# Scores of a batch in nine visits with three units in product banks, and down products with the tokens streaming in float32r

## The diff under test

The scores of a batch are visited nine times: seven times two units and twice three. Units 16 and 19 go to two of the three product banks. The order of the gate, up and projection products in the sections moves accordingly. The hidden values are split into a high and a low part on VectorE; the choice of the experts is multiplied into the gate's silu ahead of the up product (in iteration 1 into both parts, the low ones on GpSimd). The down weights are split once, in iteration 1. The down products and the product with wo keep the weights in TensorE and stream all 512 tokens, so the output has the features on the partitions; VectorE transposes it in 32x32 blocks, and the residual and the result are moved in pieces that undo the rest of the turn. The padded values have 10 columns a head instead of 32, and the buffers of the routing share room with the split hidden values.

```diff
+VCOLS = 10
+BLOCK = 32
+PIECES = D // BLOCK
-SECTIONS = SLOTS // 2
+FIRST_SECTIONS = tuple((u, u + 1) for u in range(0, SLOTS, 2))
+SECTIONS = FIRST_SECTIONS[:7] + ((14, 15, 16), (17, 18, 19))
+WIDE_UNITS = (16, 19)
...
+        def unit_bank(b, u):
+            if isinstance(b, int) and b == 0:
+                return ps_s[:, u % 2, :]
+            return ps_pair if u in WIDE_UNITS else ps_s[:, (u - u // 17) % 2, :]
...
-        def rows_of(t, b):
-            return t[bass.ds(b, 1)].rearrange("a (c p) d -> p (a c) d", p=P)
+        def piece_of(t, b, c):
+            return t[bass.ds(b, 1)].rearrange("a (t p) (c d) -> c p (a t) d", p=BLOCK, d=BLOCK)[c]
+        def rows_of_piece(t, c):
+            return t[c * BLOCK:(c + 1) * BLOCK].rearrange("p (t d) -> p t d", d=BLOCK)
...
-                    sp.dma_start(xres[:], rows_of(x, f)).then_inc(xres_in, 16)
+                    for c in range(PIECES):
+                        sp.dma_start(rows_of_piece(xres, c), piece_of(x, f, c)).then_inc(xres_in, 16)
...
-                    sp.dma_start(rows_of(out, f), y[:]).then_inc(y_out, 16)
+                    for c in range(PIECES):
+                        sp.dma_start(piece_of(out, f, c), rows_of_piece(y, c)).then_inc(y_out, 16)
...
-            def hidden(b, j):
+            def mask_gate(b, j):
+                if j == 0:
+                    dve.wait_ge(chosen_in, b * 32 + 32)
+                dve.wait_ge(silu_ready, b * TILES + j + 1)
+                nc.vector.tensor_tensor(sil[:, j % 2, :], sil[:, j % 2, :], chosen[:, j, :],
+                                        ALU.mult).then_inc(hid_masked, 1)
+                dve.wait_ge(hid_masked, b * (TILES - 1) + j + 1)
+            def hidden(b, j, masked):
+                if masked:
+                    mask_gate(b, j)
+                else:
+                    dve.wait_ge(silu_ready, b * TILES + j + 1)
                 dve.wait_ge(up_ps, b * TILES + j + 1)
-                dve.wait_ge(silu_ready, b * TILES + j + 1)
+                nc.vector.tensor_tensor(sil[:, j % 2, :], B_U[j][:], sil[:, j % 2, :], ALU.mult).then_inc(hid_ready, 1)
+                dve.wait_ge(hid_ready, b * TILES + j + 1)
                 if j == 0 and not (isinstance(b, int) and b == 0):
                     dve.wait_ge(out_ps, b)
-                nc.vector.tensor_tensor(hid[:, j, :], B_U[j][:], sil[:, j % 2, :], ALU.mult).then_inc(hid_ready, 1)
+                nc.vector.tensor_scalar(hid_hi[:, j, :], sil[:, j % 2, :], 1.0, None, ALU.mult).then_inc(hid_hi_ready, 1)
+                dve.wait_ge(hid_hi_ready, b * TILES + j + 1)
+                nc.vector.tensor_tensor(hid_lo[:, j, :], sil[:, j % 2, :], hid_hi[:, j, :].bitcast(fp32),
+                                        ALU.subtract).then_inc(hid_lo_ready, 1)
...
-                    nc.vector.tensor_tensor(y[:], B_OUT[:].rearrange("p (c d) -> p c d", d=D), xres[:],
-                                            ALU.add).then_inc(y_ready, 1)
+                    nc.vector.transpose(y[:], B_OUT[:]).then_inc(y_turned, 1)
+                    dve.wait_ge(xres_in, f * (16 * PIECES) + 16 * PIECES)
+                    dve.wait_ge(y_turned, f + 1)
+                    nc.vector.tensor_tensor(y[:], y[:], xres[:], ALU.add).then_inc(y_ready, 1)
...
+                elif u == WIDE_UNITS[0]:
+                    if isinstance(b, int) and b == NB - 1:
+                        pe.wait_ge(hid_ready, (b - 1) * TILES + TILES)
+                    else:
+                        pe.wait_ge(qk_lo_ready, (b + 1) * 4 + 4)
...
-            def down(b, c, j):
-                tok = slice(c * P, (c + 1) * P)
-                nc.tensor.matmul(B_OUT[:, tok], hid[:, j, tok], wd_s[:, j, :], start=(c == 0 and j == 0),
-                                 stop=False, skip_group_check=True)
+            def down(b, j):
+                pe.wait_ge(hid_lo_ready, b * TILES + j + 1)
+                for n, (w, h) in enumerate(((wd_hi, hid_hi), (wd_lo, hid_hi), (wd_hi, hid_lo))):
+                    nc.tensor.matmul(B_OUT[:], w[:, j, :], h[:, j, :], start=(j == 0 and n == 0), stop=False,
+                                     skip_group_check=True)
             def attention_out(b):
                 pe.wait_ge(att_ready, b + 1)
-                for c in range(NC):
-                    tok = slice(c * P, (c + 1) * P)
-                    last = nc.tensor.matmul(B_OUT[:, tok], att[:, tok], wo_s[:], start=False, stop=(c == NC - 1),
-                                            skip_group_check=True)
-                last.then_inc(out_ps, 1)
+                nc.tensor.matmul(B_OUT[:], wo_s[:], att[:], start=False, stop=True,
+                                 skip_group_check=True).then_inc(out_ps, 1)
...
                     elif k == 3:
+                        if attend:
+                            weighted(i, 0)
                         gates(2)
                         ups(2)
+                    elif k == 4:
                         gates(3)
                         ups(3)
-                    elif k == 4:
-                        if attend:
-                            weighted(i, 0)
-                    elif k == 5:
                         gates(4)
                         ups(4)
+                    elif k == 5:
                         if project:
                             projection(0)
                             projection(1)
+                            projection(2)
                     elif k == 6:
+                        if project:
+                            projection(3)
                         if attend:
                             weighted(i, 1)
...
                     elif k == 7:
-                        if project:
-                            projection(2)
-                            projection(3)
                         downs(0)
-                    elif k == 8:
                         downs(1)
                         downs(2)
                         downs(3)
-                    elif k == 9:
+                    elif k == 8:
+                        downs(4)
                         attention_out(f)
                         if attend:
                             weighted(i, 2)
```

More of the change, by code:

```diff
@@ L110, in moe_attention_program, with scratch_sb @@
         per_e, wmean = sb("per_e", [P, 2, E]), sb("wmean", [P, 2, E])
-        score, one2, rt = (hid[:, n, :].rearrange("p (c e) -> p c e", e=E) for n in (0, 3, 4))
-        one1 = y[:].rearrange("p c d -> p (c d)").rearrange("p (c e) -> p c e", e=E)
+        with ExitStack() as scratch_ctx:
+            def scratch_sb(name, shape):
+                return scratch_ctx.enter_context(nc.sbuf_tensor(name, shape, fp32))[:]
+            score = scratch_sb("score", [P, NT, E])
+            logit = scratch_sb("logit", [P, NT, E])
+            stat = scratch_sb("stat", [P, NT * E])[:, 0:NT * 6].rearrange("p (c n) -> p c n", n=6)
+            one2 = scratch_sb("one2", [P, NT, E])
+            sel = scratch_sb("sel", [P, NB, E, NC])
+            scratch_sb("room", [P, 3, S])
+            rt = scratch_sb("rt", [P, NT, E])
+            one1 = scratch_sb("one1", [P, NT, E])
+        hid_hi, hid_lo = sb("hid_hi", [P, TILES, S], fp32r), sb("hid_lo", [P, TILES, S], fp32r)
+        wd_raw = att[:].rearrange("p (t d) -> p t d", d=D)
         xn = [t[:].rearrange("p (c d) -> p c d", d=D) for t in (num, cum, rec, att)]
@@ L119, in moe_attention_program @@
         ps_av = ctx.enter_context(nc.psum_tensor("ps_av", [P, S], fp32))
-        ps_x = [ctx.enter_context(nc.psum_tensor(f"ps_x{n}", [P, S], fp32)) for n in range(3)]
+        ps_three = ctx.enter_context(nc.psum_tensor("ps_x", [P, 3, S], fp32))
+        ps_x = [ps_three[:, n, :] for n in range(3)]
+        ps_pair = ps_three[:, 0:2, :].rearrange("p a s -> p (a s)")
         (B_VT, B_G0, B_U0, B_G1, B_V, B_U1, B_G2, B_U2, B_G3, B_U3, B_G4, B_U4,
@@ L140, in moe_attention_program @@
             "scores_e", "route_step", "per_e_ready", "wmean_ps", "wd_ready"))
+        wd_in, wd_hi_ready, wd_lo_ready = (sem(n) for n in ("wd_in", "wd_hi_ready", "wd_lo_ready"))
+        hid_hi_ready, hid_lo_ready, lo_masked, y_turned = (sem(n) for n in (
+            "hid_hi_ready", "hid_lo_ready", "lo_masked", "y_turned"))
         consts, const_step, w_split, w_split_hi, sel_ready = (sem(n) for n in (
@@ L257, in iteration @@
                     sp.sem_inc(turns, 1)
+                    if isinstance(i, int) and i == 1:
+                        sp.wait_ge(lo_masked, TILES - 1)
                     load_chosen(i)
@@ L272, in _ @@
             x_load(4)
-            for dst, src in ((wo_s[:], w_o), (wd_s[:], w_down)):
-                sp.dma_start(dst, src).then_inc(late_in, 16)
+            sp.dma_start(wo_s[:], w_o).then_inc(late_in, 16)
             iteration(0, True, False, True)
@@ L348, in _, with mask_low_part @@
                     split_x(0, xa_hi, xa_lo, xa_hi_ready, xa_ready, 1)
+            def mask_low_part(j):
+                if j == 0:
+                    pool.wait_ge(chosen_in, 32)
```

(113 more changed lines are left out.)

69 lines of the change are left out of this document (31 added, 38 removed).

## The computation

```python
xn = layernorm(x)
# attention, 16 heads, 16 features each: feature map [1, q/2, (q x q)/(sqrt2*4)]
qk = tril(einsum('bhsd,bhtd->bhst', fm(xn @ Wq), fm(xn @ Wk)))
att = (qk @ (xn @ Wv)) / (denom + 1e-9)
# experts
topw, topi = top_k(sigmoid(xn @ gate_w.T + lb_bias), 2)
for e in range(8):
    m = topi == e
    wmean = (topw * m).sum() / max(m.sum(), 1)
    y = (silu(xn @ gw[e].T) * (xn @ uw[e].T)) @ dw[e].T
    ffn += where(m.any(-1), y * wmean, 0)
ffn += shared_mlp(xn)
out = x + att @ Wo + ffn
```

## Where the time went without the edit

| what | before |
|---|---|
| median of 3 runs | 619.37 us (618.83 to 621.4) |
| the profiled execution's own time | 618.64 us |
| its span in the profile | 616.9 us |
| TensorE matmul busy | 588.4 us (95%) |
| TensorE weight load busy | 387.9 us (63%) |
| ScalarE busy | 451.4 us (73%) |
| VectorE busy | 301.8 us (49%) |
| GpSimd busy | 220.6 us (36%) |
| DMA packets, MB | 68754, 87.29 |
| share of the DMA engines | 46.6% |

### One profiled run, no edit

The page is one execution under the profiler, slowest core; times in us unless marked ns, Lnnn a source line. Parts: engine busy times, 40 slices in busy tenths (PEclk is TensorE's granted clock), DMA queues, the critical chain, the costliest instruction groups (busy, mean ns, idle before and its releaser), DMA issues.

```text
span 616.9 us, 14606 instructions
## 1 busy us (share of the span) xinstructions
PE 588.4 (95%) x4828; PEld 387.9 (63%) x4828; DVE 301.8 (49%) x590; ACT 451.4 (73%) x593; POOL 220.6 (36%) x475
## 2 busy tenths in 40 slices
PE   9867888999999999999999999999999999999996
PEld 4434465666676667666676767667676767667665
DVE  7885867344443544344543544353543544352515
ACT  6688947786868787786868687786868687786841
POOL 2353423333333434333343333333333333333410
PEclk9888979999999999999999999999999999999999
DMA  3960325535264454545264455545263455545322
GB/s 117 337 220 3 120 63 176 154 105 210 59 202 120 141 172 157 154 117 195 70 205 113 139 172 155 155 127 187 70 212 101 148 162 155 155 142 175 82 53 61
DMA packets 68754, 87.29 MB, mean 141 GB/s; under 512 B 10688, under 2 KB 37568, under 8 KB 68160
## 3 DMA queue, kind: packets, MB, share of 16 engines
q1 hardware_dynamic: 68736, 87.06, 46.6%
HBM read 27.14 MB, written 9.57 MB: 59 GB/s over the span
## 4 chain that ended last, share of the span: by engine, by line
PE 82%; issue 6%; DVE 5%; ACT 5%; DMA 1%; SPq 0%; ACTq 0%; POOL 0%; DVEq 0%; POOLq 0%
PE ps_av L998 23%; PE ps_s L970 15%; PE ps_x L1012 12%; PE ps_x L950 10%; PE ps_x L952 7%; PE ps_x L951 7%; PE ps_x L1019 3%; PE ps_x L1032 2%; ACT wts L410 2%; PE ps_av L911 2%; ACT sil L427 1%; DMA xnT<-in_x 1%; PE ps_x L923 1%; DVE stat L608 1%; PE ps_x L938 0%
## 5 line engine op out<-in xcount | busy, mean ns | idle before, releaser
L410 ACT ACTIVATE wts<-ps_s 128x1024 f32<-128x1024 f32 x320 | 311.7, 1024 | 61.1 <-PE ps_s L970 59.0
L315 POOL TENSOR_SCALAR_AFFINE_SELECT wts<-wts 128x256 f32<-128x256 f32 x256 | 108.8, 449 | 167.5 <-ACT wts L410 167.5
L998 PE MATMUL ps_av<-wts,v_padded 128*32 128x512 f32 (+3 forms) x2048 | 152.4, 438 | 0.8 <-ACT raw_sums L417 0.8
L691 DVE TENSOR_TENSOR hid<-ps_x,sil 128x512 f32<-128x512 f32 x80 | 55.2, 690 | 158.6 <-PE ps_x L952 95.4
L970 PE MATMUL ps_s<-q_stack,k_stack 64*128 64x512 f32 (+3 forms) x1024 | 122.7, 346 | 4.7 <-ACT wts L410 2.6
L970 PEld LDWEIGHTS ps_s<-q_stack,k_stack 64*128 64x128 f32 x1024 | 78.8, 186 | 62.8 <-issue 35.0
L311 POOL TENSOR_SCALAR_AFFINE_SELECT wts<-wts 128x256 f32<-128x256 f32 x128 | 55.9, 436 | 154.0 <-ACT wts L410 153.4
L998 PEld LDWEIGHTS ps_av<-wts,v_padded 128*32 128x32 f32 x2048 | 58.0, 110 | 74.1 <-issue 65.7
L417 ACT ACTIVATE raw_sums<-ps_av 128x512 f32<-128x512 f32 x64 | 38.4, 600 | 60.6 <-PE ps_av L998 59.1
L1012 PE MATMUL ps_x<-wd,hid 128*128 128x128 f32 x640 | 78.2, 278 | 3.5 <-DVE hid L698 2.0
L950 PE MATMUL ps_x<-xa_hi,w_hi 128*128 128x512 f32 x176 | 78.2, 444 | 3.3 <-DVE cum L829 3.3
(11 more groups left out here) (143 smaller groups left out, 498.6 us busy)
## 6 DMA issues: line engine op xcount, KB each, us to landing
q_stack<-qk_parts SPq DMA_DIRECT2D x96, 256.0 KB, 2.4
k_stack<-qk_parts SPq DMA_DIRECT2D x96, 256.0 KB, 2.7
chosen<-choices SPq DMA_DIRECT2D x32, 256.0 KB, 4.1
sums<-raw_sums SPq DMA_DIRECT2D x64, 72.0 KB
xres<-in_x SPq DMA_DIRECT2D x16, 256.0 KB, 3.0
num<-sums SPq DMA_DIRECT2D x16, 256.0 KB, 3.3
rec<-recip SPq DMA_DIRECT2D x16, 256.0 KB, 3.3
out<-y SPq DMA_DIRECT2D x16, 256.0 KB, 2.3
```

What stands on the lines that cost most here:

```text
L315: nc.gpsimd.affine_select(out=v, in_=v, pattern=[[0, 2], [1, P]], **keep).then_inc(masked, 1)
L410: nc.scalar.activation(wts[:, g % 2, j, :], ps_s[:, u % 2, :], ACT.Square, bias=1.0, scale=0.25).then_inc(squares_ready, 1)
L691: nc.vector.tensor_tensor(hid[:, j, :], B_U[j][:], sil[:, j % 2, :], ALU.mult).then_inc(hid_ready, 1)
L998: last = nc.tensor.matmul(ps_av[32 * j:32 * j + VW, key * P:S], vp[:, key, g * GROUP + j, :], w, start=(n == 0), stop=(n == 3))
```

## Measured

Slower: a run takes 8.4% more time than it did.

The changed kernel takes 671.28 us (670.08 to 671.87, four runs), against 619.14 us for the kernel before in the same comparison: a ratio of 1.084, 95% interval 1.080 to 1.088, so 52 us slower.

The account below looks back on a forecast made before the run. The prediction took TensorE's matmuls to set the pace, with 82% of the chain of waits. It summed 619.4 - 26 (TensorE) + 7 (first and last batch) + 7 (stall) = 607 us, and predicted 606 us, range 593 to 621.

Parts of the forecast that it names:

- TensorE's saving: Down products, product with wo and one visit of scores fewer: 1.7 us a batch less, 26 us over 15 batches.
- The stall from late sums: Residual loads ahead of the sums delay the denominator VectorE awaits before the last tile: 0.5 us a batch, 7 in all.
- In the steady batches it has the room, 16 of 37 us are used: VectorE's added rounding and subtraction, 5.6 us a batch, and a transpose fit its idle time in steady batches.
- Packets as the reason for lateness: Residual and result in runs of 128 instead of 512 bytes: four times the packets, some 2.4 us more to land.
- The route to a loss that was named: 128-byte packets cost twice the assumed, denominator 5 us late, TensorE stalls 2.5 us a batch: about 625 us; slower 0.15.
- The first and last batch: VectorE's added work lies on the path in the first batch with experts and in the last: 7 us estimated.

## Review

### Why the prediction was wrong: a late copy on ScalarE, and a longer chain on VectorE behind it

The prediction was 606 us (593 to 621), faster with a chance of 0.76. The change took 671.28 against 619.14 us.

**The main cause.** Two delays stand in one row in every steady batch. First, the change moved ScalarE's copy of the first sums ahead of the third silu, and the copy waits for a DMA, the sums of the batch before. SyncE issued residual and result in four parts each, 2.05 and 2.01 us instead of 0.40 and 0.42, and those sums came 2.2 us later. ScalarE then stood 3.0 us, and the silu came 2.0 us late (5.45 us after the squares ahead of it began, against 3.44 with the copy behind the silus). Second, VectorE's work for a tile had grown from 1.4 to 2.5 us, so behind the late silu it could not catch up before TensorE needed the banks. TensorE was not busy for 12.7 of 150 us from 150 us on (137.27 busy), against 0.6 before. Moving that one copy behind the silus gave 635.47 us, 36 of the 52 us. Issuing residual and result once each, with the copy where it was, gave nearly the same, 636.9 us. Splitting only 32 of 512 columns, with the copy where it was, gave 637.68 us. The late copy and most of the split taken away together gave 614.07 us.

**TensorE's saving: nearly right.** The sum had 1.7 us a batch from float32r down products, from streaming through wo, and from one visit of scores fewer. With both the late copy and most of the split on VectorE taken away, TensorE stalled no more and a batch took 33.12 us against 34.57 before: 1.45 us saved. That kernel took 614.07 us, 0.6% less than before; so the saving is real, and it needs the split to cost next to nothing.

**The stall from late sums, put at 0.5 us a batch: the step that failed.** The prediction let the late sums delay the denominator, which VectorE awaits before the last tile. In the trace VectorE takes the denominator at 334.39 us, 6.9 us after its load was issued at 327.49, and without waiting. The one who waited was the copy on ScalarE, whose new place the prediction does not mention. With the copy moved behind the silus a batch got 2.45 us shorter; the stall of this and VectorE's split together was 3.77 us a batch, not 0.5: 53 us over 14 batches instead of 7. This is the term that turned the result.

**"In the steady batches it has the room, 16 of 37 us are used": failed too.** The sum charged VectorE's 5.6 us of splitting only in the first and last batch, because it is idle more than half of the time elsewhere. But the idle time lay elsewhere. The last three tiles now follow on each other (before, the fifth came 6.2 us behind the fourth, at 304.80 after 298.65 us), and each tile's product frees a bank. With the copy moved, VectorE worked for 9.9 us without a pause there, and 1.3 us a batch still went to this, 18 us over 14 batches: splitting 32 of 512 columns instead brought a batch from 34.44 to 33.12 us. So with the copy behind the silus and the whole split in place, a steady batch is hardly shorter than the 34.57 us of before. No run moved the fifth tile back to its section with the whole split in place; how much that alone would give is open.

**Packets as the reason for lateness: not borne out.** Four times the packets were to cost 2.4 us. What cost was issuing result and residual in four parts on SyncE: 2.01 and 2.05 us instead of 0.42 and 0.40. The sums took 5.7 us from issue to landing, against 5.6 before. With the copy behind the silus, runs of 512 bytes and single issues gave 634.24 against 635.47 us, within the spread of the runs. The route to a loss that was named, 625 us by dear packets, was the wrong one.

**The first and last batch: too small.** 7 us were estimated, 22.6 measured: 15.6 before the first output, 5.0 and 2.0 at the end. At the end four operations a tile on VectorE, 2.5 us, set the pace, and with most of the split away the last output came 22.63 instead of 26.28 us after the one before. The first batch is only partly explained. Moving the copy behind the silus gave 4.7 us. Splitting the down weights early as well, without the mean weights, gave 1.3 more, since GpSimd's mask was the next to be late. With both, TensorE was still not busy for 9.4 of the 50 us from 80 us on, against 2.4 before; the longest wait left, 4.05 us, is for VectorE, which masks three high parts ahead of the last tile. And behind the stalls TensorE's granted clock fell. This is the table of stretches, of the kernel with the copy moved (clock in the third column from the end); before the change the clock was 1.00 in each stretch from 90 to 130 us:

```profile
90.00:100.00 10.00, 4.88 (x24) 3.27 (x22) 9.79 (x14) 5.99 (x9) 5.71 (x7) 0.90 0.12 31
...
110.00:120.00 10.00, 6.47 (x23) 4.84 (x24) 5.92 (x13) 1.34 (x2) 1.83 (x4) 0.66 0.67 210
```

After a stall of 5.3 us, twelve passes of its down products started 0.43 us apart, the pace of the lower level of 1.2 GHz, and the later ones 0.23 us apart. The twelve lose about 2.3 us by this; in the changed kernel itself the slow passes are eight and lose about 1.5 us. The Trainium skill, "TensorE: Matmul & The Clock Gate", section "What's actually happening", says that the throttled state is the default and activity releases it; the trace agrees, with 0.66 granted in the stretch in which TensorE had idled. The other 9.6 us of the first batch, the 1.5 among them, were not taken apart by a run.

### What to carry to other kernels

When work moves to another section of a kernel, look at each wait of the instructions that move with it on every engine: on ScalarE a copy that waits for a DMA holds back all that stands behind it. Whether an engine has room is read from the time between the instruction that feeds it and the one that needs its result, and not from its share of busy time. Where two delays stand in one row, removing either can give back most of the cost (here 2.45 and 2.35 of 3.77 us a batch); only removing both shows what the row costs.

### What the runs showed of the hardware

- Quartering the runs of two transfers to 128 bytes raised the packets from 68,754 to 119,586 at the same 87.29 MB, and the engines' share hardly rose: 47.0% of 670.1 us against 46.6% of 616.9, over 16 engines about 439 us more, or 8.6 ns for each added packet. The mean packet took 67 ns before. The Trainium skill, "DMA: Bandwidth & Descriptors", section "Specifications", gives 512 bytes as the least transfer for the full rate. By this one would expect a longer load; a quarter of the residual, 64 KB, landed in 2.2 us, the whole in 3.0 before. As the four were issued over 1.7 us, the whole took about 3.9 us, by an estimate from these two. With the copy moved, going back to runs of 512 bytes and single issues changed the kernel's time by 1.2 us of 635, within the spread of the runs.
- Issuing was the dearer part: each further issue on SyncE took about 0.5 us (2.05 us for four, 0.40 for one), and what stood behind it in that queue came later, except where it had waited for something else anyway: the sums came 2.2 us later behind 3.2 us of added issuing.
- Loading weights of 10 instead of 32 columns a head shortened the weight load from 110 to 92 ns and left the weighted products nearly as they were: 2.36 us before, 2.34 after, for 32 of them.
